# Fused graph, attention and expert network on one core: five operations moved within a round of the attention loop

## Chip, core and metric

One core of one Trainium2 chip. The metric is the time of one execution in microseconds (us), as the median of several runs; beside it there is one profiled execution, whose trace is read below.

## The reference

Input x is 128 graphs of 64 nodes with 128 features, adj 128 x 64 x 64 and a node mask. Four layers follow, each added to x after a layer normalisation of its input:

```
x = x + graph_conv(layernorm(x), adj)
x = x + attention_and_experts(layernorm(x))
x = x + masked_graph_attention(layernorm(x), adj)
x = x + shared_and_gated_experts(layernorm(x))
```

The change is in the first half of the second layer. It works on v = layernorm(x):

```
h = rmsnorm(v, ln1_w)
q, k, v' = h @ wq.T (4 heads of 32), h @ wk.T, h @ wv.T (2 heads each)
q, k     = q * cos + rotate_half(q) * sin, the same for k
att      = softmax(causal(q @ k.T / sqrt(32)))        # 64 x 64 per graph and head
x1       = v + (att @ v') @ wo.T
flat     = rmsnorm(x1, ln2_w)
logits   = flat @ router_w.T                          # 8 experts, the best 2 are taken
```

Then each of the eight experts works on the rows that chose it (silu(flat @ w1.T) * (flat @ w3.T)) @ w2.T. Everything is in 32-bit floating point.

## The kernel before

The rows (two graphs to a tile of 128) make 64 tiles. x stays in on-chip memory. There are four stages, one after the other: the graph convolution, attention with routing (`attention`), the expert products (`experts`, 136 tiles of rows picked by expert), and the last two layers in one loop (`last_round`).

`attention` treats the tiles in 16 groups of four. It is software-pipelined: `pipeline` calls `body(i, q)` once a round, for each engine, and in round i the engine does one piece of each of five or six groups: i, i-1, ..., i-5. The order of the pieces within `body` is written by hand and is the order in which the engine executes them; an engine doesn't pass an instruction that waits. Semaphores connect the engines. In what follows a round is one such turn, and odd and even are by i. Work on one group goes through these pieces, in order:

- VectorE, round i-1: statistics of the next group's rows (L662, L671). GpSimd: `roots`, the inverse roots rr (L797, L802). VectorE, round i: shift (L710), f = layernorm(x) (L750).
- ScalarE, round i: h = x * rr + shift, the normalisation (L886, four instructions, one a tile).
- round i+1: TensorE transposes h into hT_ps (L954); ScalarE copies it to hT (L852); TensorE makes the queries' and keys' product (L970) and the values' product (L979); VectorE turns them by cos and sin into turn, half and kk (L721 to L728); ScalarE copies the values to vx (L878); TensorE transposes queries (L1010, as products with the identity that add turn and half) and keys (L1014); ScalarE copies qT and kT (L893, L894).
- round i+2: TensorE scores (a mask product L929 and 64 small products L936); VectorE maximum (L700) and difference (L704); ScalarE exponential (L869).
- round i+3: TensorE transposes the exponentials (L963), ScalarE copies pT (L857), TensorE multiplies them with the values (L999, y_ps, whose last column is the sum); VectorE reciprocal (L733) and multiply to y (L736); TensorE transposes y (L1020), ScalarE copies yT (L899), TensorE makes the output product with wo (L1026); VectorE adds it to f (L766) and to x (L775); ScalarE sums squares (L906).
- round i+4: GpSimd makes r3 from them (L810, L812); TensorE transposes f (L947), ScalarE copies fT (L847) and writes flat = f * r3 (L863); TensorE makes the router's product (L990), VectorE multiplies it by r3 to lg (L742). In odd rounds VectorE then chooses the two experts of 8 tiles in a chain of 13 small instructions (`choose`, L609 to L621, with the four of f laid between) and TensorE counts ranks (L1032 to L1035), which VectorE takes over in L770.
- In even rounds VectorE computes the places (`place`, L627 to L637); GpSimd writes the rows of flat to their experts' regions in memory, eight indirect transfers a round (L826).

Accumulator memory has eight banks of 512 numbers a partition. Scores take banks 0 to 3, the values' product bank 0, qT_ps and kT_ps banks 1 and 2, lg_ps and rank_ps the upper half of bank 3, hT_ps bank 4, fT_ps bank 5, the queries' and keys' product both of these, pT_ps and y_ps banks 6 and 7, yT_ps bank 6, the output product bank 7. So the values' product waits until VectorE has taken the difference of the scores (`centred`), and the scores of odd and even rounds wait for lg (`lg_ok`) and for L770 (`rank_got`). vx has two buffers: ScalarE's copy of one group's values waits for the attention-times-values product of the group two before it (`y_done`), which runs in the same round.

The order on TensorE in a round is: scores (i-2), transposes of f (i-4), of h (i-1), of the exponentials (i-3), the queries' and keys' product and the values' product (i-1), router's product (i-4), attention-times-values (i-3), transposes of queries and keys (i-1), of y (i-3), output product (i-3), ranks. On ScalarE: fT (i-4), hT (i-1), pT (i-3), flat (i-4), exponential (i-2), vx (i-1), h (i), qT and kT (i-1), yT (i-3), squares (i-3).

Of the kernel before, what the change touches and what calls it, by code (L numbers as in the profile page):

```python
# [20 lines left out]
P = 128  # L21
# [438 lines left out]
def attention(nc, c, sem_of):  # L460
# [4 lines left out]
    with ExitStack() as ctx:  # L465
# [100 lines left out]
        def vector(eng):  # L566
# [107 lines left out]
            def body(i, q):  # L674
# [38 lines left out]
                if live(g):  # L713
# [15 lines left out]
                    m.then_inc(s.turned, 1)  # L729
                g = i - 3  # L730
# [7 lines left out]
                g = i - 4  # L738
                if live(g):
                    eng.wait_ge(s.lg_done, g + 1)  # L740
                    eng.wait_ge(s.r3_ok, 2 * g + 2)
                    eng.tensor_tensor(lg[:, tile4(g), :], lg_ps, r3[:, tile4(g)].unsqueeze(2).broadcast_to([P, GT, NE]), ALU.mult)\  # L742
                       .then_inc(s.lg_ok, 1)
# [10 lines left out]

                if live(g) and q % 2 == 1:
                    eng.wait_ge(s.lg_ok, g + 1)
                    route(g, 0, normalise)
                else:
                    for t in range(GT):
                        normalise(t)  # L760
# [74 lines left out]
        def scalar(eng):  # L835
# [5 lines left out]
            def body(i, q):  # L841
                b = q % 2
                g = i - 4
# [4 lines left out]
                g = i - 1  # L848
                if live(g):
                    eng.wait_ge(s.hT_done, g + 1)  # L850
                    need(eng, s.v_done, g - 1)
                    eng.activation(hT[:, 1 - b], hT_ps, ACT.Copy, scale=ln1[:, 0:1]).then_inc(s.hT_ok, 1)  # L852
# [6 lines left out]
                if live(g):  # L859
                    eng.wait_ge(s.r3_ok, 2 * g + 2)  # L860
                    need(eng, scattered[q], 32 * (g - q))
                    for t in range(GT):
                        m = eng.activation(flat[:, q // 2, q % 2 * GT + t, :], f[:, q, t, :], ACT.Copy,  # L863
                                           scale=r3[:, bass.ds(g * GT + t, 1)])
                    m.then_inc(s.flat_ok, 1)
                g = i - 2
# [14 lines left out]
                g = i  # L881
                if live(g):
                    eng.wait_ge(s.shift_ok, g + 1)
                    need(eng, s.hT_done, g - 1)
                    for t in range(GT):
                        m = eng.activation(h[:, b, t, :], c.x[:, bass.ds(g * GT + t, 1), :].rearrange("p a f -> p (a f)"),  # L886
                                           ACT.Identity, scale=rr[:, b, GT + t:GT + t + 1], bias=shift[:, b, t:t + 1])
                    m.then_inc(s.h_ok, 1)
# [6 lines left out]
                g = i - 3  # L895
                if live(g):
                    eng.wait_ge(s.yT_done, g + 1)
                    need(eng, s.at_done, g - 1)
                    eng.activation(yT[:, 1 - b], yT_ps, ACT.Copy).then_inc(s.yT_ok, 1)  # L899
# [12 lines left out]
        def tensor(eng):  # L912
# [6 lines left out]
            def body(i, q):  # L919
                b = q % 2  # L920
                g = i - 2
# [27 lines left out]
                g = i - 1  # L949
                if live(g):  # L950
                    eng.wait_ge(s.h_ok, g + 1)
                    need(eng, s.turned, 2 * g - 1)
                    for t in range(GT):
                        m = eng.transpose(hT_ps[:, t, :], h[:, 1 - b, t, :], c.ident[:])  # L954
                    m.then_inc(s.hT_done, 1)
# [37 lines left out]
                if live(g):  # L993
# [8 lines left out]
                    m.then_inc(s.y_done, 1)  # L1002
                g = i - 1
# [12 lines left out]
                g = i - 3  # L1016
                if live(g):
                    eng.wait_ge(s.y_ok, g + 1)
                    for t in range(GT):
                        m = eng.transpose(yT_ps[:, t, :], y[:, 1 - b, t, :], c.ident[:])  # L1020
                    m.then_inc(s.yT_done, 1)
# [888 lines left out]
```

## Time and profile before

| | us |
|---|---|
| median of 3 runs | 1060.63 |
| the three runs | 1057.6, 1060.63, 1060.8 |
| the profiled execution | 1058.89 |
| its span | 1057.1 |
| TensorE busy (matmuls) | 857.3 (81%) |
| VectorE busy | 687.4 (65%) |
| ScalarE busy | 586.1 (55%) |
| GpSimd busy | 474.6 (45%) |

In the rows PE is TensorE's matmul queue and PEld its weight loads, DVE VectorE, ACT ScalarE, POOL GpSimd. The span is that of the engines' records; the execution's own time is 1.8 us longer. Busy shares are means over four stages with different limits. The rounds of attention that this is about lie between 120 and 375 us.

### The profile page before, as it was taken

Reading aid. Unit: us, or ns where it says so; the run is one execution under the profiler, and the core shown is the slowest. Engines: PE = TensorE matmul, PEld = TensorE weight load, DVE = VectorE, ACT = ScalarE, POOL = GpSimd, SP = SyncE. Lnnn points to the kernel's source line nnn. Section 1 sums busy time; section 2 is a strip of 40 time slices with the busy share of each in tenths; the row PEclk is TensorE's granted clock in tenths of the full one; section 3 lists DMA queues with packets and bytes.
Section 4 is the critical chain, followed back from the end, with each engine's and each line's share of the span. In section 5 each row is a group of like instructions: output and inputs, shape, how many; then the busy total and the mean of one; then the engine's idle time right before and its main releaser. Section 6 shows DMA issues by size and latency. Waiting matters only on the chain.

```text
span 1057.1 us, 27066 instructions
## 1 busy us (share of the span) xinstructions
PE 857.3 (81%) x8337; PEld 717.7 (68%) x8354; DVE 687.4 (65%) x2285; ACT 586.1 (55%) x1456; POOL 474.6 (45%) x645
## 2 busy tenths in 40 slices
PE   1888587888888723999999999991369999899987
PEld 1877477777777722999999999991236565656554
DVE  2677567776787564666666666663458888778753
ACT  2557466766667411565656565661156666566653
POOL 3556311776776673912121110005676666657200
PEclk9888799998989755999999999996579999899999
DMA  9700000111111121522222222211111211111000
GB/s 236 192 2 1 1 2 2 33 37 37 38 34 38 41 68 46 132 60 80 60 79 60 60 60 60 60 53 39 40 33 39 58 45 50 38 45 49 21 20 21
DMA packets 75301, 54.63 MB, mean 52 GB/s; under 512 B 20033, under 2 KB 68365, under 8 KB 75085
## 3 DMA queue, kind: packets, MB, share of 16 engines
q1 hardware_dynamic: 62429, 29.63, 10.5%
q0 software_dynamic: 9904, 19.71, 6.5%
q10 hardware_dynamic: 2880, 4.19, 1.5%
q8 instruction: 46, 0.75, 0.3%
q14 instruction: 42, 0.34, 0.1%
HBM read 31.47 MB, written 22.02 MB: 51 GB/s over the span
## 4 chain that ended last, share of the span: by engine, by line
PE 57%; DVE 16%; issue 9%; ACT 8%; POOL 6%; DMA 3%; SPq 1%; DVEq 0%; another core or an unknown queue 0%; POOLq 0%; ACTq 0%
PE d_ps L1175 18%; PE d_ps L1183 9%; PE e_ps L1633 4%; PE e_ps L1708 3%; ACT b_h L886 2%; PE e_ps L1637 2%; PE b_ps L1026 2%; PE e_ps L1706 2%; PE b_ps L999 2%; PE d_ps L1166 2%; POOL e_got L1346 2%; PE b_ps L979 2%; POOL rows L826 2%; PE b_ps L990 2%; DVE e_st L1455 1%
## 5 line engine op out<-in xcount | busy, mean ns | idle before, releaser
L1175 PE MATMUL d_ps<-d_rT,d_ws 128*128 128x128 f32 x1632 | 208.1, 278 | 0.2
L1175 PEld LDWEIGHTS d_ps<-d_rT,d_ws 128*128 128x128 f32 x1632 | 195.4, 194 | 2.7 <-DVE d_hid L1238 2.6
L1346 POOL DMA_INDIRECT e_got<-picked,e_at x128 | 124.9, 976 | 154.4 <-SPq L1152 98.3
L826 POOL DMA_INDIRECT rows<-b_flat,b_slot x128 | 126.4, 988 | 38.3 <-issue 38.0
L1234 DVE SCALAR_TENSOR_TENSOR d_u<-d_th,d_ps 128x384 f32<-128x384 f32 x136 | 75.4, 554 | 103.4 <-ACT d_th L1213 103.4
L1183 PE MATMUL d_ps<-w,d_hid 128*128 x816 | 113.7, 276 | 0.5 <-DVE d_hid L1238 0.5
L1183 PEld LDWEIGHTS d_ps<-w,d_hid 128*128 128x128 f32 x816 | 102.4, 193 | 0.7 <-issue 0.7
L1200 ACT ACTIVATE d_y<-d_ps 128x128 f32<-128x128 f32 x136 | 37.8, 278 | 115.5 <-PE d_ps L1183 115.5
L1557 ACT ACTIVATE e_z<-x,e_shift,e_rstd 128x128 f32 (+1 forms) x128 | 52.7, 482 | 79.5 <-POOL e_shift L1340 79.5
L1238 DVE SCALAR_TENSOR_TENSOR d_hid<-d_u,d_ps 128x384 f32<-128x384 f32 x136 | 75.3, 554 | 6.6 <-PE d_ps L1175 0.5
L1553 ACT ACTIVATE e_e<-e_ps,cols 128x512 f32<-128x512 f32 x96 | 64.2, 682 | 12.2 <-PE e_ps L1637 8.4
L1128 POOL TENSOR_SCALAR masked<-masked 128x256 f32<-128x256 int32 x16 | 17.3, 1082 | 114.3 <-PE d_ps L1166 114.2
L1213 ACT ACTIVATE d_th<-d_ps 128x384 f32<-128x384 f32 x136 | 66.8, 491 | 2.9 <-PE d_ps L1175 1.5
L1207 ACT ACTIVATE d_ws<-w 128x341 f32 x136 | 66.3, 488 | 0.0
L1166 PE MATMUL d_ps<-tab,d_rows 128*128 128x128 f32 x136 | 38.5, 283 | 32.3 <-DMA d_rows<-rows 29.0
L1393 DVE SCALAR_TENSOR_TENSOR x<-e_got,weight,x 128x128 f32<-128x128 f32 (+1 forms) x128 | 36.8, 349 | 42.1 <-DMA e_got<-picked,e_at 37.4
L1633 PE MATMUL e_ps<-e_z2T,eW 128*128 128x512 f32 x128 | 61.0, 599 | 0.0
L1205 ACT ACTIVATE d_rT<-d_ps,cols 128x128 f32<-128x128 f32 x136 | 49.4, 363 | 17.2 <-PE d_ps L1166 17.2
L1229 DVE COPY d_ws<-w 128x341 f32 x136 | 47.8, 352 | 12.8 <-issue 12.8
L1633 PEld LDWEIGHTS e_ps<-e_z2T,eW 128*128 128x128 f32 x128 | 24.5, 191 | 30.8 <-issue 30.6
L1166 PEld LDWEIGHTS d_ps<-tab,d_rows 128*128 128x128 f32 x136 | 19.6, 144 | 35.7 <-DMA d_rows<-rows 29.3
L1708 PE MATMUL e_ps<-eW,e_e2g 128*128 128x128 f32 x256 | 42.0, 290 | 0.0
(293 smaller groups left out, 2020.3 us busy)
## 6 DMA issues: line engine op xcount, KB each, us to landing
d_rows<-rows SPq DMA_DIRECT2D x136, 64.0 KB, 1.8
picked<-d_y SPq DMA_DIRECT2D x136, 64.0 KB, 1.6
out<-x SPq DMA_DIRECT2D x16, 256.0 KB, 2.4
w<-in_w SPq DMA_DIRECT2D x1, 2728.0 KB
rows<-b_flat,b_slot POOLq DMA_INDIRECT x128, 2.2
masked<-in_nodemask POOLq DMA_DIRECT2D x16, 128.0 KB, 3.4
e_got<-picked,e_at POOLq DMA_INDIRECT x128, 2.5
adj<-in_adj SPq DMA_DIRECT2D x8, 128.0 KB, 9.5
```

Of the source, the lines that this page charges most:

```text
L826: eng.indirect_dma_start(c.dram["rows"], bass.IndirectOffsetOnAxis(ap=slot[:, par, k, t:t + 1], axis=0), flat[:, par, t, :], None).then_in ...
L1166: eng.transpose(rT_ps[1 - b], rows[:, (q - 1) % U, :], c.ident[:]).then_inc(s.rT_done, 1)
L1175: m = eng.matmul(out[:, cols], ws[:, b, k, cols], rT[:, b], start=True, stop=True)
L1183: m = eng.matmul(y_ps[1 - b], hid[:, 1 - b, n * P:n * P + P], c.w2[:, bass.ds(e, 1), n, :].rearrange("p a f -> p (a f)"), start=(n == 0), ...
L1207: eng.activation(ws[:, 1 - b, 0, 0:HID], c.w13[:, bass.ds(e, 1), 0, :].rearrange("p a h -> p (a h)"), ACT.Copy)\
L1213: eng.activation(th[:, b], a_ps[b], ACT.Tanh, scale=0.5).then_inc(s.th_ok, 1)
L1234: eng.scalar_tensor_tensor(u[:, b], th[:, b], 1.0, a_ps[b], ALU.add, ALU.mult).then_inc(s.u_ok, 1)
L1238: eng.scalar_tensor_tensor(hid[:, b], u[:, b], 0.5, b_ps[b], ALU.mult, ALU.mult).then_inc(s.hid_ok, 1)
L1346: eng.indirect_dma_start(got[:, q, k, t, :], None, c.dram["picked"], bass.IndirectOffsetOnAxis(ap=at[:, q, k, t:t + 1], axis=0)).then_inc( ...
L1553: return eng.activation(out, in_, ACT.Relu, bias=bias)
L1633: eng.matmul(e1_ps[e], c.eW1[:, e, :], z2T[:], start=True, stop=True).then_inc(s.e1_done, 1)
L1708: eng.matmul(out_ps[:, t, :], e2g[:, k, cols], c.eW3[:, k, :], start=False, stop=False)
```

## The change

Five pieces are moved within `body`; their instructions and waits are unchanged. On TensorE the transposes of h go to the head of the round, ahead of the scores, and those of y ahead of those of the queries and keys. On ScalarE the copy of hT goes ahead of that of fT, the normalisation h ahead of the exponential and of the copy of the values, and the copy of yT ahead of those of qT and kT. On VectorE the router's multiply (lg) goes ahead of the reciprocal and multiply that make y. The other stages are as they were.

```diff
--- before.py
+++ after.py
@@ -727,6 +727,12 @@
                     for a in range(2):
                         m = eng.tensor_tensor(kk[:, :, :, a], k1, k2, ALU.add)
                     m.then_inc(s.turned, 1)
+                g = i - 4
+                if live(g):
+                    eng.wait_ge(s.lg_done, g + 1)
+                    eng.wait_ge(s.r3_ok, 2 * g + 2)
+                    eng.tensor_tensor(lg[:, tile4(g), :], lg_ps, r3[:, tile4(g)].unsqueeze(2).broadcast_to([P, GT, NE]), ALU.mult)\
+                       .then_inc(s.lg_ok, 1)
                 g = i - 3
                 if live(g):
                     eng.wait_ge(s.y_done, g + 1)
@@ -735,12 +741,6 @@
                     need(eng, s.yT_done, g - 1)
                     eng.tensor_tensor(y[:, 1 - b].rearrange("p (k t) (a d) -> p k (t a) d", k=2, d=HD), y_ps[:, :, :, 0:HD],
                                       rcp[:].unsqueeze(3).broadcast_to([P, 2, 2 * H, HD]), ALU.mult).then_inc(s.y_ok, 1)
-                g = i - 4
-                if live(g):
-                    eng.wait_ge(s.lg_done, g + 1)
-                    eng.wait_ge(s.r3_ok, 2 * g + 2)
-                    eng.tensor_tensor(lg[:, tile4(g), :], lg_ps, r3[:, tile4(g)].unsqueeze(2).broadcast_to([P, GT, NE]), ALU.mult)\
-                       .then_inc(s.lg_ok, 1)
                 if live(i):
                     need(eng, s.flat_ok, i - 3)
                     need(eng, s.fT_done, i - 3)
@@ -752,6 +752,7 @@
                         if t == GT - 1:
                             m.then_inc(s.f_ok, 1)
 
+                g = i - 4
                 if live(g) and q % 2 == 1:
                     eng.wait_ge(s.lg_ok, g + 1)
                     route(g, 0, normalise)
@@ -840,16 +841,16 @@
 
             def body(i, q):
                 b = q % 2
+                g = i - 1
+                if live(g):
+                    eng.wait_ge(s.hT_done, g + 1)
+                    need(eng, s.v_done, g - 1)
+                    eng.activation(hT[:, 1 - b], hT_ps, ACT.Copy, scale=ln1[:, 0:1]).then_inc(s.hT_ok, 1)
                 g = i - 4
                 if live(g):
                     eng.wait_ge(s.fT_done, g + 1)
                     need(eng, s.lg_done, g - 1)
                     eng.activation(fT[:, b], fT_ps, ACT.Copy, scale=c.ln2).then_inc(s.fT_ok, 1)
-                g = i - 1
-                if live(g):
-                    eng.wait_ge(s.hT_done, g + 1)
-                    need(eng, s.v_done, g - 1)
-                    eng.activation(hT[:, 1 - b], hT_ps, ACT.Copy, scale=ln1[:, 0:1]).then_inc(s.hT_ok, 1)
                 g = i - 3
                 if live(g):
                     eng.wait_ge(s.pT_done, g + 1)
@@ -863,6 +864,14 @@
                         m = eng.activation(flat[:, q // 2, q % 2 * GT + t, :], f[:, q, t, :], ACT.Copy,
                                            scale=r3[:, bass.ds(g * GT + t, 1)])
                     m.then_inc(s.flat_ok, 1)
+                g = i
+                if live(g):
+                    eng.wait_ge(s.shift_ok, g + 1)
+                    need(eng, s.hT_done, g - 1)
+                    for t in range(GT):
+                        m = eng.activation(h[:, b, t, :], c.x[:, bass.ds(g * GT + t, 1), :].rearrange("p a f -> p (a f)"),
+                                           ACT.Identity, scale=rr[:, b, GT + t:GT + t + 1], bias=shift[:, b, t:t + 1])
+                    m.then_inc(s.h_ok, 1)
                 g = i - 2
                 if live(g):
                     eng.wait_ge(s.centred, 2 * g + 2)
@@ -878,25 +887,17 @@
                         m = eng.activation(vx[r, 1 - b, :, :, k, 0:HD],
                                            v_ps[r].rearrange("p t j (g e) -> p (t j) g e", g=KV), ACT.Copy)
                     m.then_inc(s.v_ok, 1)
-                g = i
-                if live(g):
-                    eng.wait_ge(s.shift_ok, g + 1)
-                    need(eng, s.hT_done, g - 1)
-                    for t in range(GT):
-                        m = eng.activation(h[:, b, t, :], c.x[:, bass.ds(g * GT + t, 1), :].rearrange("p a f -> p (a f)"),
-                                           ACT.Identity, scale=rr[:, b, GT + t:GT + t + 1], bias=shift[:, b, t:t + 1])
-                    m.then_inc(s.h_ok, 1)
+                g = i - 3
+                if live(g):
+                    eng.wait_ge(s.yT_done, g + 1)
+                    need(eng, s.at_done, g - 1)
+                    eng.activation(yT[:, 1 - b], yT_ps, ACT.Copy).then_inc(s.yT_ok, 1)
                 g = i - 1
                 if live(g):
                     eng.wait_ge(s.qkT_done, g + 1)
                     need(eng, s.s_done, g - 1)
                     eng.activation(qT[:, 1 - b], qT_ps, ACT.Copy)
                     eng.activation(kT[:, 1 - b], kT_ps, ACT.Copy).then_inc(s.qkT_ok, 1)
-                g = i - 3
-                if live(g):
-                    eng.wait_ge(s.yT_done, g + 1)
-                    need(eng, s.at_done, g - 1)
-                    eng.activation(yT[:, 1 - b], yT_ps, ACT.Copy).then_inc(s.yT_ok, 1)
                 g = i - 3
                 if live(g):
                     eng.wait_ge(s.x1_ok, g + 1)
@@ -918,6 +919,13 @@
 
             def body(i, q):
                 b = q % 2
+                g = i - 1
+                if live(g):
+                    eng.wait_ge(s.h_ok, g + 1)
+                    need(eng, s.turned, 2 * g - 1)
+                    for t in range(GT):
+                        m = eng.transpose(hT_ps[:, t, :], h[:, 1 - b, t, :], c.ident[:])
+                    m.then_inc(s.hT_done, 1)
                 g = i - 2
                 if live(g):
                     eng.wait_ge(s.v_ok, g + 1)
@@ -946,13 +954,6 @@
                     for t in range(GT):
                         m = eng.transpose(fT_ps[:, t, :], f[:, q, t, :], c.ident[:])
                     m.then_inc(s.fT_done, 1)
-                g = i - 1
-                if live(g):
-                    eng.wait_ge(s.h_ok, g + 1)
-                    need(eng, s.turned, 2 * g - 1)
-                    for t in range(GT):
-                        m = eng.transpose(hT_ps[:, t, :], h[:, 1 - b, t, :], c.ident[:])
-                    m.then_inc(s.hT_done, 1)
                 g = i - 3
                 if live(g):
                     eng.wait_ge(s.e_ok, g + 1)
@@ -1000,6 +1001,12 @@
                                                pT[:, 1 - b, t, k, N * j:N * j + N], vx[:, 1 - b, 2 * t + j, k],
                                                start=True, stop=True)
                     m.then_inc(s.y_done, 1)
+                g = i - 3
+                if live(g):
+                    eng.wait_ge(s.y_ok, g + 1)
+                    for t in range(GT):
+                        m = eng.transpose(yT_ps[:, t, :], y[:, 1 - b, t, :], c.ident[:])
+                    m.then_inc(s.yT_done, 1)
                 g = i - 1
                 if live(g):
 
@@ -1013,12 +1020,6 @@
                     for t in range(GT):
                         m = eng.transpose(kT_ps[:, t * P:t * P + P], kk[:, t].rearrange("p k a d -> p (k a d)"), c.ident[:])
                     m.then_inc(s.qkT_done, 1)
-                g = i - 3
-                if live(g):
-                    eng.wait_ge(s.y_ok, g + 1)
-                    for t in range(GT):
-                        m = eng.transpose(yT_ps[:, t, :], y[:, 1 - b, t, :], c.ident[:])
-                    m.then_inc(s.yT_done, 1)
                 g = i - 3
                 if live(g):
                     eng.wait_ge(s.yT_ok, g + 1)
```

## Rows read from the trace of the kernel before

**Rows 1.** Busy time by stage: length, PE, PEld, DVE, ACT, POOL, granted clock, DMA share, GB/s.

```profile
153.46:349.51 196.05, 163.60 (x2603) 146.92 (x2603) 144.95 (x436) 129.20 (x321) 122.29 (x136) 0.97 0.10 31
```

**Rows 2.** Chain that ended last, rounds 3 to 16: start, us, engine, what, line.

```profile
153.46 1.17 PE b_ps L1026 x8
...
212.16 1.17 PE b_ps L1026 x8
...
227.65 1.17 PE b_ps L1026 x8
...
241.94 1.17 PE b_ps L1026 x8
...
259.50 1.17 PE b_ps L1026 x8
...
273.78 1.17 PE b_ps L1026 x8
...
349.51 1.17 PE b_ps L1026 x8
```

**Rows 3.** List of waits, 120 to 395 us: total, times, longest.

```profile
PE b_ps L1026 <- ACT b_yT L899: 25.8, 16, 1.8
```

**Rows 4.** Timeline, TensorE and VectorE, round 11: start, us, engine, line.

```profile
265.87 1.15 PE L979 MATMUL b_ps<-wv,b_hT 128*64 128x64 f32 x32 [0.40 <-DVE b_s_sb L704]
...
269.08 0.30 PEld L1010 LDWEIGHTS b_ps<-tab,b_turn 128*128 128x128 f32 x2
...
269.48 0.69 DVE L736 TENSOR_TENSOR b_y<-b_ps,b_rcp 128x512 f32<-128x512 f32 x1
```

**Rows 5.** Timeline, ScalarE, round 11, in brackets the idle time before and its releaser.

```profile
269.24 1.22 ACT L878 ACTIVATE b_vx<-b_ps 64x512 f32<-64x512 f32 x2 [2.24 <-PE b_ps L999]
...
270.49 1.65 ACT L886 ACTIVATE b_h<-x,b_shift,b_rr 128x128 f32<-128x128 f32 x4
...
272.16 0.60 ACT L893 ACTIVATE b_qT<-b_ps 128x512 f32<-128x512 f32 x1
...
273.13 0.60 ACT L899 ACTIVATE b_yT<-b_ps 128x512 f32<-128x512 f32 x1
```

**Rows 6.** Timeline, round 17: y's multiply and yT's transposes.

```profile
357.47 0.69 DVE L736 TENSOR_TENSOR b_y<-b_ps,b_rcp 128x512 f32<-128x512 f32 x1
...
358.21 1.12 PE L1020 MATMUL b_ps<-tab,b_y 128*128 128x128 f32 x4 [1.08 <-DVE b_y L736]
```

**Rows 7.** Timeline, TensorE's weight loads, round 9: queries' and keys' transposes.

```profile
237.23 0.30 PEld L1010 LDWEIGHTS b_ps<-tab,b_turn 128*128 128x128 f32 x2
...
239.45 0.47 PEld L1020 LDWEIGHTS b_ps<-tab,b_y 128*128 128x128 f32 x4
```

**Rows 8.** Timeline, round 9 into 10: router's last step, addition, scores.

```profile
242.24 0.25 DVE L621 TENSOR_TENSOR b_ra<-o 128x64 f32<-128x64 f32 x1
...
243.13 0.69 DVE L766 TENSOR_TENSOR b_f<-b_ps,b_f 128x512 f32<-128x512 f32 x1 [0.64 <-PE b_ps L1026]
...
244.22 1.01 PE L929 MATMUL b_ps<-b_causal,b_ident 128*128 128x256 bf16 x4 [0.88 <-DVE b_rank L770]
```

**Rows 9.** Timeline, VectorE, round 2.

```profile
136.68 0.96 DVE L721 TENSOR_TENSOR b_turn<-b_ps,tab 128x768 f32<-128x768 f32 x1 [0.38 <-PE b_ps L970]
```

**Rows 10.** Timeline, GpSimd, near the end of the row writes.

```profile
385.71 0.96 POOL L826 DMA_INDIRECT rows<-b_flat,b_slot  x1 [0.30 <-DVE b_slot L637]
```

**Rows 11.** Granted clock of TensorE: window, length, busy, clock, DMA share, GB/s.

```profile
244.00:246.00 2.00, 1.78 (x59) 0.50 0.14 41
...
304.00:306.00 2.00, 1.12 (x18) 0.79 0.21 66
```

**Rows 12.** Timeline, GpSimd, rounds 9 and 10.

```profile
231.05 0.19 POOL L810 TENSOR_SCALAR b_var<-b_ssq 128x4 f32<-128x4 f32 x1 [1.54 <-ACT b_junk L906]
...
243.50 0.96 POOL L826 DMA_INDIRECT rows<-b_flat,b_slot  x1 [0.30 <-issue]
...
245.34 0.31 POOL L810 TENSOR_SCALAR b_var<-b_ssq 128x4 f32<-128x4 f32 x1 [0.88 <-ACT b_junk L906]
```

## The prediction, made before the changed kernel had run

> **What bounds the kernel now.** The profiled execution took 1058.89 us (its span 1057.1), 1.74 below the median of 1060.63. I read first the windows by stage: the attention loop, from the first output product (L1026, called "the product" here) to that of round 16, takes 196.05 us, and no engine fills it; TensorE is busy 163.6, VectorE 145, ScalarE 129, GpSimd 122 [rows 1]. So the loop is a chain through several engines. The chain of waits shows its period: products start at 153.46, ..., 349.51, that is 13 intervals [rows 2]. They alternate: 14.28 us after a product of an even round (259.50 to 273.78) and 15.49 after one of an odd round (212.16 to 227.65), where VectorE has the router's steps to do as well. The list of waits names what ends last before the product: TensorE waits 16 times, 25.8 us in all, for ScalarE's copy of yT [rows 3].
>
> The timeline of one even interval shows the ring. Product at 259.50; VectorE adds, takes statistics, maximum and difference of the scores; TensorE's values product waits for the difference (L704) and starts at 265.87; router and attention-times-values products follow, and the queries' transposes start at 269.08 [rows 4]. From there ScalarE sets the end: it waits 2.24 us for TensorE before the values' copy (269.24), then does the normalisation h (270.49, 1.65), qT (272.16), kT and only then yT (273.13, 0.60), which releases the next product at 273.78 [rows 2, 5]. That stretch, 269.08 to 273.78, is 4.70 us. The reader should see two idlers in it: ScalarE idle before it, and h standing in the queue ahead of three copies.
>
> **The change part by part.** No instruction is added or removed; each edit moves one.
>
> *yT transposes and copy ahead (the large term).* VectorE's y is ready at 269.48 + 0.69 = 270.17 [rows 4]. A transpose that waits for y starts 0.05 after it (358.16 to 358.21 in a round where nothing else is there) [rows 6]. So TensorE now stands still from 269.08 to 270.22, a new wait of 1.14 us, behind which the 20 queries' and keys' transposes are queued. Those 20 take 2.22 us (237.23 to 239.45), 0.111 each [rows 7]; with the four of yT it is 2.66. The product is next in the queue at 270.22 + 2.66 = 272.88. ScalarE's yT copy is not in the way: yT is done about 0.6 after 270.22, the copy takes 0.60, and it ends near 271.5, under the queries' transposes. The product starts 273.78 - 272.88 = 0.90 us earlier. The bounds: if what goes is only the longest wait that the list shows for the product, 1.8 [rows 3], the gain is 1.8 - 1.14 = 0.66; if y were ready without any wait, the product would stand at 269.08 + 2.66 and the gain be 2.04. I take 0.90, since it comes from start times in one round.
>
> *qT and kT copies behind yT.* The copies start 0.49 apart (272.16, then two more to 273.13) and the second lasts 0.60 [rows 5], so they end 1.09 after their start, which is some 0.2 after the product's. The scores need them 1.3 after the product's start. On TensorE the product (8 at 0.111, 0.89) and now the next group's four transposes (0.44) lie ahead of the scores, 1.33. So they are just covered. Without that cover each round would pay up to 0.44. I cost it at nothing.
>
> *h ahead of the exponential.* Its input, shift, is on VectorE right behind the difference, the thing that the exponential waits for, so h waits for nothing new; 1.65 us move into the place where ScalarE idles 2.24 [rows 5]. Behind it the exponential ends 1.65 later, but its reader is the next round's transposes. This edit alone takes qT and kT out from behind h (qkT is done near 269.08 + 2.22 + 0.27 = 271.57, and the copy starts at 272.16), worth 0.5 at most; after the first edit it is what keeps ScalarE free at 271. If it were missing, yT's copy would wait for h until 272.14. I count it inside the 0.90.
>
> *hT transposes ahead of the scores, hT copy ahead of fT.* 0.44 of TensorE moves to a place where it waits anyway. In odd rounds the scores wait for rank (0.88 at 244.22) [rows 8], and the four transposes go under that. The copy of hT comes a copy earlier, and the queries' product with it, but the values' product still waits for VectorE's difference (0.40 now) [rows 4], which only grows by what is gained. Nothing in the steady round; something in the filling rounds, below.
>
> *The router's multiply ahead of y on VectorE.* 0.18 us at a place where VectorE idles some 0.7 before the reciprocal. Its inputs are there: the router's product is issued before the attention-times-values product. In odd rounds this starts the router's steps 0.2 to 0.27 earlier. That matters: the last of them, L621, ends at 242.49, and the addition that the product releases starts at 243.13, 0.64 of slack [rows 8]. The product comes 0.90 earlier, the steps 0.25: 0.64 - 0.90 + 0.25 = about 0. The rank products, which wait for L621, come a little late, and I charge 0.1 for each of the 6 odd intervals.
>
> *Filling rounds.* The first product is reached through three rounds in which h(1) stands between copies and VectorE waits 0.38 for the queries' product (136.68) [rows 9]. Following the order by hand: 0.12 in round 1, 0.43 and 0.30 in rounds 2 and 3 as hT comes earlier, then 0.38 at the first yT. Sum 1.2, between 0.4 and 1.7.
>
> *Sum.* 1.2 + 13 x 0.90 - 6 x 0.1 = 12.3 us, by which round 16's product comes earlier. The last two rounds have no queries and don't change. What follows them is GpSimd's row writes: the write at 385.71 had only 0.30 of idle time before it, which VectorE's slots ended [rows 10], so the chain through the engines and GpSimd's own queue arrive together. Both started from round 16, so both shift by the same 12.3, and so does everything behind.
>
> *The clock.* TensorE's granted clock is 0.97 on the mean of the loop [rows 1]; it is full but for two places, where it falls to 0.50 at 244 and again after 304 [rows 11], the first time within the product's waits, the 1.8 before it and the 0.88 for rank behind it. The interval from 241.94 to 259.50 is 17.56 instead of 15.49: 2.07 us for one fall [rows 2]. The change removes the 1.8 before the product, and fills most of the 0.88; it brings 1.14 at another place, followed by 3.5 us of work without a wait. I take both falls as gone: 2 x 2.07 = 4.1 more. With them kept it is 0. [...]
>
> **Rivals.**
>
> (a) *Forecast*: 12.3 + 4.1 = 16.4. The profiled execution would be 1042.5; against the median 1044.2. I say 1044. Chance 0.50; own range 1041 to 1047.
>
> (b) *The ring shortens, the clock still falls twice*: 12.3, so 1048.3. Why not: the waits that stood before both falls go. Why: other waits of the same size had none, so something else may decide. 0.25.
>
> (c) *GpSimd becomes the bound.* From L810 at 231.05 to the end of its eighth row write at 243.50 + 0.96 it works 13.41 us, then idles 0.88 [rows 12]. The new even interval is 14.28 - 0.90 = 13.38. So GpSimd is late by some 0.03 to 0.1 there, and has 1 us or so back in the odd one (14.7). It decides only if its round grows by 0.6; then the even intervals keep their length, 6 x 0.9 = 5.4 goes, and the gain is 7 to 11: 1050 to 1054. 0.12.
>
> (d) *Nothing*: the 1.14 is larger than I think (y held up by the router's multiply waiting for r3), and takes the gain: 1060. For that y would have to come 0.9 later each round. GpSimd begins on r3 3.4 after the product (227.65 to 231.05), and y's multiply runs 10.0 after it (259.50 to 269.48) [rows 2, 4, 12], so r3 has 6.6 us. 0.05.
>
> (e) *Slower through the clock.* The new 1.14 and the longer wait before the values' product, both in every round, let the clock fall in many rounds instead of two. Each fall is 2.07; 13 would cost 11 x 2.07 = 22.8 more, so 22.8 - 12.3 = 10.5 slower, 1071. It decides from the eighth fall (12.3/2.07 = 6 more than now). Against it: today's waits per round are longer in sum. 0.04.
>
> (f) *More than forecast*: later stages shift against the falls of the clock, or the filling rounds give more: 1036 to 1040. 0.04.
>
> **The numbers.** Predicted 1044, the likeliest. Range 1039 to 1053, which leaves out (d), (e), half of (f) and the upper end of (c), and takes in that the runs before lie 3 us apart. About 0.3% (3.2 us) can be told from no change. Faster: (a), (b), (c), (f) = 0.91, and a little of (d); same 0.05, slower 0.04.
>
> **What would show it.** In the trace after: TensorE's wait for b_yT at L1026 gone from the list of waits, one for b_y at L1020 of about 1.1 us 16 times; products 13.4 and 14.7 apart; ScalarE's h starting right behind flat and its wait before vx down from 2.24 to 0.5; no granted clock of 0.50 between the first product and round 16's. Wrong would be: L1020 waiting over 2 us, a wait for ScalarE's kT copy at L929 in even rounds over 0.3, GpSimd without idle before L810 and ScalarE waiting for b_r at L863, or more clock falls.

## The result, and the profile after

The median is 1045.14 us (1041.45 to 1048.91 in 4 runs) against 1060.72 (1057.6 to 1061.48): ratio 0.9878, 95% interval 0.9844 to 0.9913, so 1.2% faster and clear of the noise. 1044 was forecast, 1039 to 1053 the range. The profiled execution took 1048.91, its span 1047.0 against 1057.1, so it is one of the long ones.

First the chain of waits of one even interval (start, us, engine and line). The output product ("the product", now L1027) is followed by the next one after 13.34:

```profile
255.38 0.91 PE b_ps L1027 x8
...
261.44 0.04 issue
261.49 1.15 PE b_ps L980 x32
262.64 0.99 PE b_ps L991 x8
263.63 1.15 PE b_ps L1000 x32
264.78 0.02 issue
264.80 0.27 DVE b_rcp L739
265.07 0.02 issue
265.10 0.70 DVE b_y L742
265.80 0.05 issue
265.85 0.66 PE b_ps L1008 x4
266.50 1.79 PE b_ps L1017 x16
268.29 0.44 PE b_ps L1021 x4
268.73 0.91 PE b_ps L1027 x8
```

It is the chain that was forecast: VectorE's difference ends, the values' product starts at once (261.49), the router's and the attention-times-values products follow, then reciprocal and y, TensorE's transposes of y at 265.85, 0.05 after y, then the 20 transposes of queries and keys, then the product. ScalarE is not in it any more. 255.22 to 268.56 (matmul starts) answers to 259.50 to 273.78 in [rows 2]. The list of waits says the same, and answers to [rows 3]:

```profile
PE b_ps L1008 <- DVE b_y L742: 17.6, 16, 1.4
...
PE b_ps L1027 <- ACT b_yT L894: 1.4, 2, 0.7
```

The 25.8 us in 16 times before the product are 1.4 in 2 now, and the wait has gone to the transposes of y, 17.6 in 16. ScalarE in the same interval (idle time before, in brackets), to be held against [rows 5]:

```profile
261.68 1.63 ACT L872 ACTIVATE b_h<-x,b_shift,b_rr 128x128 f32<-128x128 f32 x4
...
264.86 1.21 ACT L887 ACTIVATE b_vx<-b_ps 64x512 f32<-64x512 f32 x2 [0.61 <-PE b_ps L1000]
266.54 0.60 ACT L894 ACTIVATE b_yT<-b_ps 128x512 f32<-128x512 f32 x1 [0.47 <-PE b_ps L1008]
268.76 0.60 ACT L899 ACTIVATE b_qT<-b_ps 128x512 f32<-128x512 f32 x1 [1.63 <-PE b_ps L1021]
```

h runs at 261.68, before the values' copy, whose wait is 0.61 instead of 2.24; yT's copy ends at 267.14, 1.4 before the product needs it. In the odd round the router's last step, the addition, the ranks and the scores are, against [rows 8]:

```profile
269.44 0.23 DVE L621 TENSOR_TENSOR b_ra<-o 128x64 f32<-128x64 f32 x1
...
269.66 0.69 DVE L767 TENSOR_TENSOR b_f<-b_ps,b_f 128x512 f32<-128x512 f32 x1
...
269.72 0.20 PE L1033 MATMUL b_ps<-b_m,low 128*128 128x64 bf16 x1
...
270.74 0.60 PE L937 MATMUL b_ps<-b_causal,b_ident 128*128 128x256 bf16 x4
```

The addition had 0.64 of idle time before it and has none: VectorE runs into it straight from L621. The scores start 2.18 after the product (2.28 before, at 244.22).

So the order did what it should. TensorE's clock did not. In what follows a fall is a stretch in which the clock granted to TensorE is 0.50, the lower of its two levels (1.2 instead of 2.4 GHz). These are windows of TensorE (length, busy, granted clock, DMA share, GB/s), against [rows 11]:

```profile
138.00:142.00 4.00, 4.00 (x21) 0.57 0.00 0
220.00:224.00 4.00, 3.62 (x18) 0.57 0.23 70
248.00:252.00 4.00, 2.92 (x36) 0.50 0.16 49
280.00:284.00 4.00, 2.94 (x14) 0.50 0.19 59
```

Between 130 us and round 16's product it falls to 0.50 four times, not twice: once in the filling rounds and in three odd intervals. It also falls at another place. In the kernel before both falls begin 1.6 to 1.8 us behind the product; here the three in the loop begin 9.6, 9.8 and 11.8 behind it, near the new wait. Two of them begin before that wait: the attention-times-values product (L1000) of round 10 already takes 2.04 instead of the 1.21 that it takes at full clock, and the wait for y comes after it.

```profile
245.52 1.15 PE L980 MATMUL b_ps<-wv,b_hT 128*64 128x64 f32 x32 [0.87 <-DVE b_s_sb L704]
...
247.59 2.04 PE L1000 MATMUL b_ps<-b_vx,b_pT 128*64 128x66 f32 x32
250.71 1.12 PE L1008 MATMUL b_ps<-tab,b_y 128*128 128x128 f32 x4 [1.08 <-DVE b_y L742]
```

GpSimd's last row write, behind which the next stage begins, starts at 399.27 (408.34 before):

```profile
399.27 0.96 POOL L827 DMA_INDIRECT rows<-b_flat,b_slot  x1 [0.31 <-issue]
```

Start-to-start times of the product, all kernels, from the timelines. "Loop" is from round 3's product to round 16's; falls are intervals in it that hold a fall of the clock. Odd is the interval without a fall that starts in round 5, 7, 9, 11 or 13: there are five of these, not six, since round 15's is shorter (14.68 before). Median is of all runs of a kernel, the loop and the falls are of its one profile.

| kernel | even | odd | loop | falls | median |
|---|---|---|---|---|---|
| before | 14.29 | 15.48 | 196.05 | 2 | 1060.72 |
| changed | 13.34 | 14.54 | 187.23 | 3 | 1045.14 |
| changed, second profile | 13.34 | 14.55 | 183.58 | 2 | 1047.04 |
| e1 yT ahead | 13.38 | 14.81 | 187.42 | 3 | 1048.48 |
| e2 yT on TensorE only | 15.27 | 16.46 | 207.74 | 2 | 1070.46 |
| e3 h only | 13.73 | 14.94 | 187.03 | 2 | 1048.44 |
| e4 hT only | 14.28 | none | 197.02 | 5 | 1055.95 |
| e5 split | 12.45 | 14.55 | 174.19 | 0 | 1035.11 |
| e6 y late | 13.94 | none | 195.59 | 5 | 1061.99 |
| e7 more on GpSimd | 13.35 | 14.55 | 184.60 | 1 | 1051.57 |
| e8 changed, filled | 13.34 | 14.55 | 180.38 | 0 | 1043.87 |
| e9 before, filled | 14.29 | 15.48 | 191.97 | 0 | 1054.06 |
| e10 split more | 12.24 | 14.54 | 174.35 | 1 | 1033.54 |
| e11 lg back | 13.34 | 14.83 | 190.54 | 4 | 1048.75 |

The medians of the kernel before beside them were 1058.43 (e1 to e4), 1058.52 (e5 to e7 and the second profile), 1058.77 (e8 to e10) and 1055.56 (e11).

Of the 30 falls in these loops 29 are in odd intervals (the other is in e2, round 6). How much one costs goes with its length: the mean clock of the interval is 0.80 or 0.81 where it cost 2.0 to 2.6 us, and 0.89 or 0.90 where it cost 0.8 to 1.7 (e4 is left out, which has no odd interval to compare with).

### The profile page after: what moved, and what is told of

The parts are those of the page before. It is cut to its first block, busy times and chain, and to the rows that moved or that the text cites. A ratio compares the mean times of both kernels' runs of the same rounds, so it can differ in the third digit from the quotient of the medians.

```text
span 1047.0 us, 27082 instructions
## 1 busy us (share of the span) xinstructions
PE 854.8 (82%) x8353; PEld 713.3 (68%) x8354; DVE 687.0 (66%) x2285; ACT 585.4 (56%) x1456; POOL 475.0 (45%) x645
## 4 chain that ended last, share of the span: by engine, by line
PE 61%; DVE 17%; POOL 8%; issue 7%; ACT 3%; DMA 3%; SPq 1%; DVEq 0%; ACTq 0%; POOLq 0%
PE d_ps L1176 18%; PE d_ps L1184 9%; PE e_ps L1634 5%; POOL rows L827 4%; PE b_ps L1017 3%; PE e_ps L1638 3%; PE e_ps L1709 3%; PE e_ps L1707 2%; PE d_ps L1167 2%; PE b_ps L1000 2%; DVE b_mx L700 2%; DVE e_st L1456 1%; PE b_ps L980 1%; DVE b_s_sb L704 1%; POOL e_got L1347 1%
```

## The experiments

Line numbers are each kernel's own. The edits are shown shortened: `...` stands for arguments, and a line such as `g = i - 2: scores` names a piece that stays where it is.

**Parts of the change by themselves.** e1 is the kernel before with yT ahead on both engines:

```diff
  # tensor
+ g = i - 3: wait y_ok; eng.transpose(yT_ps[:, t, :], y[:, 1 - b, t, :], c.ident[:])
  g = i - 1: queries' and keys' transposes
- g = i - 3: wait y_ok; eng.transpose(yT_ps[:, t, :], ...)
  # scalar
+ g = i - 3: eng.activation(yT[:, 1 - b], yT_ps, ACT.Copy)
  g = i - 1: eng.activation(qT[:, 1 - b], qT_ps, ACT.Copy); the same for kT
- g = i - 3: eng.activation(yT[:, 1 - b], yT_ps, ACT.Copy)
```

> The kernel before with one part of the change: the transposes of y ahead of those of queries and keys on TensorE, and the copy of yT ahead of qT and kT on ScalarE. h stays behind the values' copy. Theory (the ring closes over y, yT, its copy and the output product; h only has to be out of the way): the copy of yT then starts when h ends, about 3.1 us after the attention-times-values product, still before TensorE is through the queries' and keys' transposes at 3.8. Even intervals between output products 13.3 to 13.4 us at full clock, odd ones about 14.6, as in the changed kernel; median 1044 to 1050. Rival (what gave the time is h, which stood in front of the copies): intervals stay at 14.3 and 15.5, median 1060.

Measured: 13.38 and 14.81, ratio 0.9898 (0.9837 to 0.996). The theory holds: with h still behind the values' copy the even interval is within 0.04 of the changed kernel's. The odd one is 0.2 longer than expected; the router's multiply is still behind y here, and e11 shows that this is what it costs.

e2 is the tensor part of this diff alone; ScalarE still copies qT, kT, yT.

> The kernel before with the transposes of y ahead of those of queries and keys on TensorE alone; ScalarE still copies qT and kT before yT. Theory: the output product now waits for three copies that start only when the 24 transposes are done: 1.14 wait + 2.66 + 0.2 + 0.49 + 0.49 + 0.60 = about 5.4 us after the attention-times-values product instead of 4.70, so intervals 0.7 longer (15.0 and 16.2), 13 x 0.7 = 9 us slower, 1068 to 1072. Rival (TensorE's order is what matters, the copies are hidden): 0.9 shorter, 1048.

Measured: 15.27 and 16.46, 1.0 longer each where 0.7 was expected; ratio 1.0123 (1.0086 to 1.0161). Half of the edit is a loss, and the timeline shows it: qT's copy starts when the keys' transposes are done, yT's is third, and the product waits 1.66 for it.

```profile
249.18 0.60 ACT L893 ACTIVATE b_qT<-b_ps 128x512 f32<-128x512 f32 x1 [1.02 <-PE b_ps L1020]
...
250.15 0.61 ACT L899 ACTIVATE b_yT<-b_ps 128x512 f32<-128x512 f32 x1
...
250.80 1.16 PE L1026 MATMUL b_ps<-wo,b_yT 128*128 128x128 f32 x8 [1.66 <-ACT b_yT L899]
```

e3 moves only h.

```diff
  # scalar
+ g = i: wait shift_ok; eng.activation(h[:, b, t, :], ..., ACT.Identity, ...)
  g = i - 2: exponential
  g = i - 1: copy of the values to vx
- g = i: wait shift_ok; eng.activation(h[:, b, t, :], ...)
```

> The kernel before with only the normalisation h moved ahead of the exponential on ScalarE. Theory: qT's copy starts when its transposes are done (2.5 after the attention-times-values product) and no longer after h (3.1), so the output product comes 0.5 earlier: intervals 13.8 and 15.0, 13 x 0.5 + 1 in the filling rounds = 7.5 us, median 1051 to 1055. Rival (h is the whole gain): 13.3 and 14.5, 1045. Other rival (h hidden already): 1060.

Measured: 13.73 and 14.94, 0.55 shorter; ratio 0.9904 (0.9869 to 0.9939). The intervals are as expected, the median of 1048.44 is not: it lies 2.6 below the range. In the profile the loop is 9.0 shorter, of which 2.4 is the clock, since its two falls cost 0.8 each and not 2. qT's copy now waits for its transposes and no longer stands behind h, and the product waits 1.23:

```profile
236.40 0.60 ACT L893 ACTIVATE b_qT<-b_ps 128x512 f32<-128x512 f32 x1 [1.15 <-PE b_ps L1014]
...
237.37 0.60 ACT L899 ACTIVATE b_yT<-b_ps 128x512 f32<-128x512 f32 x1
...
238.03 1.16 PE L1026 MATMUL b_ps<-wo,b_yT 128*128 128x128 f32 x8 [1.23 <-ACT b_yT L899]
```

e4 moves only hT's transposes and copy.

```diff
  # tensor
+ g = i - 1: eng.transpose(hT_ps[:, t, :], h[:, 1 - b, t, :], c.ident[:])
  g = i - 2: scores; g = i - 4: transposes of f
- g = i - 1: eng.transpose(hT_ps[:, t, :], ...)
  # scalar
+ g = i - 1: eng.activation(hT[:, 1 - b], hT_ps, ACT.Copy, ...)
  g = i - 4: eng.activation(fT[:, b], fT_ps, ACT.Copy, ...)
- g = i - 1: eng.activation(hT[:, 1 - b], ...)
```

> The kernel before with only the transposes of h moved ahead of the scores on TensorE and the copy of hT ahead of that of fT on ScalarE. Theory: the values' product waits for VectorE's difference of the scores, not for hT, so the steady intervals stay at 14.3 and 15.5 (within 0.1); the first three rounds may give up to 1 us; median 1058 to 1061. Rival (an earlier hT shortens the ring): intervals 0.4 shorter, 1055.

Measured: even 14.28, as forecast; all five odd intervals held a fall of the clock, so there is no clean odd one. Ratio 0.9973 (0.9951 to 0.9995), so 2.5 us by the medians, where at most 1 was expected: a miss. Part of it is in the filling rounds, the first product stood at 152.03, 1.4 earlier; where the rest comes from stays open, and so does the length of an odd interval at full clock.

e11 takes the router's multiply back behind y in the changed kernel.

```diff
- g = i - 4: eng.tensor_tensor(lg[:, tile4(g), :], lg_ps, r3..., ALU.mult).then_inc(s.lg_ok, 1)
  g = i - 3: reciprocal and multiply to y
+ g = i - 4: eng.tensor_tensor(lg[:, tile4(g), :], ...)
```

> The changed kernel with the one edit on VectorE taken back: the router's multiply stands behind y again. Theory (in odd rounds the router's steps end just when the addition starts, so they set the odd interval if they start later): even intervals stay at 13.34, odd ones at full clock become 14.7 to 14.8 instead of 14.54, 6 x 0.2 = 1.2 us, median 1045 to 1049. Rival (the edit does nothing): 14.54.

Measured: even 13.34, the one odd interval at full clock 14.83, 0.28 over the changed kernel's 14.55. e1, which also has the multiply behind y, has 14.80 and 14.81. The small edit works, in odd rounds alone: there VectorE's router steps set the interval. Against the kernel before beside it the median gains 6.8 us, where the changed kernel gained 15.6 and 11.5; five times 0.28 is 1.4 of the gap, the profile has four falls, and the rest stays open.

**Is the new wait on the ring?** e6 doubles y's multiply:

```diff
+ eng.tensor_tensor(spare[:, 1 - b]..., y_ps[...], rcp..., ALU.mult)
  eng.tensor_tensor(y[:, 1 - b]..., y_ps[...], rcp..., ALU.mult).then_inc(s.y_ok, 1)
```

> The changed kernel with a second multiply of y's size on VectorE (into a spare tile, 0.61 to 0.69 us) before the one that makes y. Theory (the new wait for y at the transposes is on the ring): TensorE waits 1.75 instead of 1.14, every interval 0.6 longer, 13.95 and 15.15, 8 us over the changed kernel, 1053. Rival (there is slack on the way from y to the product): intervals 13.3 to 13.5, 1045 to 1047.

Measured: even 13.94, 0.60 longer, and the idle time of the transposes 1.68 instead of 1.08:

```profile
210.75 0.66 PE L1011 MATMUL b_ps<-tab,b_y 128*128 128x128 f32 x4 [1.68 <-DVE b_y L745]
```

But the median is 1061.99, 15 to 17 above the changed kernel's two and not 8: 5 of 5 odd intervals held a fall, each 1.4 to 1.7 over 14.55 + 0.6. No odd one at full clock is left, so that the odd interval grows by the same 0.60 is not shown.

**The clock.** The changed kernel was profiled again.

> The changed kernel once more, for a second profile beside the others on one chip. Theory (the order of the round sets intervals at full clock; the places where TensorE's clock falls are set by something that is not in the order): 13.34 and 14.54 again wherever the clock is full, falls of the clock at other rounds or in another number than in the first profile, times between 1041 and 1049. Rival (the falls belong to the new order): three falls in the loop at the same rounds, 7, 9 and 11.

Measured: the same intervals to 0.01, falls in the filling rounds and in the intervals of rounds 7 and 13 (7, 9 and 11 the first time), both 11.8 behind the product, six runs of 1042.36 to 1048.02, ratio 0.9888 (0.9854 to 0.9922). Then e8 fills TensorE's new wait with work that nobody reads:

```diff
+ for _ in range(16):
+     eng.matmul(ps[:, 1, 0:96], c.ones16[:], c.low16[:, 0:96], start=True, stop=True)
  eng.wait_ge(s.y_ok, g + 1)
```

> The changed kernel with 16 small products whose result nobody reads (into a bank that the queries' transposes overwrite next) on TensorE in its new wait for y; no instruction that does work is moved. Theory (the ring sets the intervals, the falls of the clock depend on TensorE's waits in the round): 13.34 and 14.54 as before, with no fall of the clock between the first output product and round 16's, so 1039 to 1043 in nearly all runs. Rival (the falls don't hang on this wait): one to three falls as in the two profiles of the changed kernel, runs spread over 1041 to 1049.

e9 does it in the kernel before, ahead of the wait for yT's copy.

```diff
+ for _ in range(32):
+     eng.matmul(ps[:, 7, 0:96], c.ones16[:], c.low16[:, 0:96], start=True, stop=True)
  eng.wait_ge(s.yT_ok, g + 1)
```

> The kernel before with 32 such small products on TensorE in its wait for the copy of yT, ahead of the output product. Theory: intervals 14.3 and 15.5 as before at full clock, no falls in the loop, 1054 to 1056; the difference to the changed kernel with the same filling is then the order alone, 12 to 14 us. Rival: the same falls as in the kernel before, 1058 to 1060.

The filling takes 0.85 and 1.52 us, in the waits; what remains of them is 0.29 and 0.42 (e8, then e9):

```profile
219.72 0.85 PE L1007 MATMUL b_ps<-low,ones 128*128 128x96 bf16 x16
220.87 0.66 PE L1010 MATMUL b_ps<-tab,b_y 128*128 128x128 f32 x4 [0.29 <-DVE b_y L742]
```

```profile
209.96 1.52 PE L1025 MATMUL b_ps<-low,ones 128*128 128x96 bf16 x32
211.91 1.16 PE L1028 MATMUL b_ps<-wo,b_yT 128*128 128x128 f32 x8 [0.42 <-ACT b_yT L899]
```

The granted clock is 1.00 over the whole loop in both (in the changed kernel's two profiles it is 0.95 and 0.98 on the mean), and the intervals are those of the unfilled kernels at full clock:

```profile
154.12:334.50 180.38, 167.44 (x2812) 1.00 0.11 34
```

```profile
153.20:345.17 191.97, 176.30 (x3019) 1.00 0.11 32
```

The runs of e8 lie within 1041.87 and 1044.72, and e9's median is 4.7 below the kernel before. This pair gives the order alone: loop 191.97 - 180.38 = 11.59 us. (Their medians are only 10.2 apart, where 12 to 14 was expected, and e8's is 0.9 above its range. In their profiles e8 begins the loop's first transposes 2.2 later, at 123.66 against 121.49, and takes 3.5 longer from the last row write to the end of the span, 648.4 against 644.9; neither lies where the two differ, and what causes them stays open. So the loop shows 11.59 for the order, and the whole execution 10.2.)

**The next bound.** e5 puts 8 of the 20 transposes into the wait:

```diff
+ if live(i - 1): queries(i - 1, (0, 1))      # qT tiles 0 and 1
  yT transposes
+ if live(i - 1): queries(i - 1, (2, 3)); keys' transposes
```

> The changed kernel with the queries' transposes of tiles 0 and 1 (8 of 24 TensorE instructions, 0.89 us) put into the new wait for y, ahead of y's transposes. Simple theory (the ring is all there is): the output product comes 0.89 us earlier each round, even intervals 12.45, odd 13.65, a pair 26.1 instead of 27.88, 11 us faster than the changed kernel, 1034. Theory of the next bound: GpSimd works 13.4 a round and waits 0.5 for VectorE's moments in one round of two, so a pair can't be under 27.3, and in odd rounds VectorE's router steps end just when the addition starts today, so the odd interval keeps its length; a pair 27.2 to 27.5, 3 us faster than the changed kernel, 1039 to 1043.

Measured: even 12.45, the 0.89 to the hundredth; odd 14.55, unchanged; no fall in the loop; median 1035.11, ratio 0.979 (0.9758 to 0.9821), 10 below the changed kernel's first median and 12 below its second, taken beside it. Neither theory had it whole: the median is near the simple one's 1034, but the odd interval kept its length as in the other, and a pair takes 27.0. The order gives 6.2 of it (loop 174.19 against e8's 180.38, both without a fall); much of the rest is the clock. In the odd round the product is early (230.02) and VectorE's addition starts only when L621 is through:

```profile
228.20 0.66 PE L1019 MATMUL b_ps<-tab,b_y 128*128 128x128 f32 x4
...
230.02 1.06 PE L1032 MATMUL b_ps<-wo,b_yT 128*128 128x128 f32 x8
...
231.81 0.23 DVE L621 TENSOR_TENSOR b_ra<-o 128x64 f32<-128x64 f32 x1
231.95 0.68 DVE L767 TENSOR_TENSOR b_f<-b_ps,b_f 128x512 f32<-128x512 f32 x1
...
232.09 0.20 PE L1038 MATMUL b_ps<-b_m,low 128*128 128x64 bf16 x1 [1.01 <-DVE b_ra L621]
```

GpSimd has no idle time between its eighth write and the next L811:

```profile
220.38 0.96 POOL L827 DMA_INDIRECT rows<-b_flat,b_slot  x1 [0.30 <-issue]
221.41 0.19 POOL L811 TENSOR_SCALAR b_var<-b_ssq 128x4 f32<-128x4 f32 x1
...
233.97 0.96 POOL L827 DMA_INDIRECT rows<-b_flat,b_slot  x1 [0.30 <-issue]
235.00 0.19 POOL L811 TENSOR_SCALAR b_var<-b_ssq 128x4 f32<-128x4 f32 x1
```

e7 gives GpSimd a second power of 1.04 us a round in the changed kernel.

```diff
+ eng.tensor_tensor(spare[:, b], var3[:, b], c.minus_half[:, 0:GT], ALU.pow)
  eng.tensor_tensor(r3[:, tile4(g)], var3[:, b], c.minus_half[:, 0:GT], ALU.pow).then_inc(s.r3_ok, 1)
```

> The changed kernel with a second power of r3's size on GpSimd (into a spare tile, 1.04 us) before r3. Theory (GpSimd has no more than 0.1 us to spare in a pair of rounds beyond its waits): its round becomes 14.45, a pair 29.4 instead of 27.88, 6 x 1.5 = 9 us in the loop and 3 to 5 at the end, where GpSimd's row writes are the bound: 1056 to 1060. Rival (GpSimd is far from being the bound in the loop): only the end, 1048 to 1050, pairs within 0.2 of 27.9.

Measured: 13.35 and 14.55 until round 10; then 13.82, 15.19 and 14.51, where ScalarE waits for r3:

```profile
259.31 1.28 ACT L866 ACTIVATE b_flat<-b_f,b_r 128x128 f32<-128x128 f32 x4 [2.89 <-POOL b_r L815]
...
274.49 1.28 ACT L866 ACTIVATE b_flat<-b_f,b_r 128x128 f32<-128x128 f32 x4 [3.41 <-POOL b_r L815]
```

So GpSimd is the bound there, but only after it has used up what it had to spare in five rounds: its L812 starts 3.3 us behind the product in round 5 and 5.9 behind it in round 10. The loop is 4.2 longer than e8's, a fall of the clock included, and not 9, and the median of 1051.57 lies between the two ranges that were given.

e10 puts two of the keys' transposes into e5's wait as well.

```diff
  queries(g, (0, 1))
+ eng.wait_ge(s.turned, 2 * g + 2)
+ for t in (0, 1): eng.transpose(kT_ps[:, t * P:t * P + P], kk[:, t]..., c.ident[:])
```

> The split kernel (queries' transposes of two tiles in the wait for y) with two of the keys' transposes in the wait as well, 0.22 us more of it filled. Simple theory (the ring): even intervals 12.23, odd 14.55, 1.3 us faster than the split kernel. Theory of the next bound (GpSimd has run without idle time in the split kernel, VectorE's router steps set the odd interval): a pair stays at 26.9 to 27.0 and the median within 1 us of 1035.

Measured: even 12.24, odd 14.54, median 1033.54, ratio 0.9773 (0.9747 to 0.9799). The simple theory gave the intervals, and the 1.6 between the medians of e5 and e10 is near its 1.3, though the runs overlap (1033.67 to 1036.91 and 1031.94 to 1035.97). GpSimd's rounds, from L811 to L811, are 13.42 and 13.38, without a break; two of them are 26.8, the pair of intervals 26.8 too:

```profile
208.73 0.19 POOL L811 TENSOR_SCALAR b_var<-b_ssq 128x4 f32<-128x4 f32 x1
...
222.15 0.19 POOL L811 TENSOR_SCALAR b_var<-b_ssq 128x4 f32<-128x4 f32 x1
...
235.53 0.19 POOL L811 TENSOR_SCALAR b_var<-b_ssq 128x4 f32<-128x4 f32 x1
```

This is the fastest kernel of the study. VectorE still sets the odd round, and GpSimd's work is now as long as the pair. But nothing shows that GpSimd sets the time: its L811 starts 5.19 behind the product in round 7 and again in round 9, so it does not fall behind, and in the whole loop only one instruction waits for it, 0.6 once. The floor of 27.3 that I had given was too high by 0.5: GpSimd's wait for the moments, which it counted in, is not there in these rounds.

## Why the prediction was right, and where not

- *yT ahead, 0.90 a round*: 0.95 measured in even intervals, 0.94 in odd ones. The new wait was forecast at 1.14 and the transposes 0.05 after y; the weight loads' idle time is 1.22, the matmuls' 1.08, and 0.05 was exact.
- *h, inside the 0.90*: confirmed. Alone it is worth 0.55, a little over the 0.5 that was said to be the most (the start times given with it, 271.57 and 272.16, make 0.59); with yT ahead it is worth nearly nothing (e1, 13.38).
- *qT and kT covered*: confirmed in even rounds (no wait for kT at the scores' 256.65).
- *Router's multiply and the 0.1 a odd round*: the odd interval shrank by 0.94, so no 0.1 was lost. Without the edit it would have been 0.28 longer (e11). There are five such intervals, not six.
- *Filling rounds, 1.2*: from the first transposes of h to the first product it is 31.71 us in e9 and 30.46 in e8, 1.25. In the changed kernel's profile it is 32.09, because a fall of the clock lies in it.
- *The order, 12.3 together*: 11.59 + 1.25 = 12.8 in the profiles of e9 and e8; their medians differ by 10.2.
- *The end*: round 16's product 8.64 earlier, the last row write 9.07. That the row writes shift with the loop held, within 0.4.
- *The clock, 4.1 more*: this is the step that failed. "I take both falls as gone" is wrong in both profiles of the changed kernel: 3 and 2 falls in the loop and one in the filling rounds. What it said of the old place is borne out, since no fall begins right behind the product any more. What it put at nothing is the new place: all five falls in the loop begin 9.6 to 11.8 us behind the product. That the new wait alone put them there is not shown: in e4, which does not have it and moves only hT, the five begin 9.8 to 10.0 behind. In the first profile the falls cost 187.23 - 180.38 = 6.9 in the loop and 1.6 before it, where the kernel before had paid 196.05 - 191.97 = 4.1. The price of a fall, 2.07, was right for the kernel before; in the new order it is 1.6 to 2.6. The traces thus show rival (b), the shorter ring with the falls kept (1048.3), rather than the forecast's way to 1044. Rival (e), that the wait for y lets the clock fall in more rounds, is what e6 shows, with five falls in five; the changed kernel stands between.

The profiled execution was forecast at 1042.5 and took 1048.91. It gained 10.0, the order's 12.8 less 4.4 for the clock, and 1.6 elsewhere (1.0 of it behind the row writes). The median gained 15.6, close to 16.4 (11.5 in the second set of runs, 1047.04 against 1058.52), with the clock's part unexplained run by run: only profiled executions show where it falls. The four runs, 1041.45, 1042.49, 1047.8 and 1048.91, may be executions with few and with more falls, and the filled kernel's narrow 1041.9 to 1044.7 fits that. It is not shown: their mean granted clocks over the whole execution are 0.928, 0.926, 0.928 and 0.921, so 1041.45 and 1047.8 have the same. So the number was met partly by luck: the order gave 0.5 more than forecast, and the clock less.

What decides when the clock falls stays open. It is not the length of one wait: it stayed full through most of the waits of 1.8 in the kernel before. It is not the sum of a round's waits either, as rival (e) had it: an odd interval before held 0.88, 0.34 and 1.78 of waits on TensorE and fell in 2 of 5, one of the changed kernel holds 0.23, 0.74 and 1.08 and fell in 3 and 2 of 5. It has to do with TensorE's waits: filling one of them ended the falls in the loop in the profiles of e8 and e9, and there was none in e5, whose wait was filled with useful work; but e10 had one. "TensorE: Matmul & The Clock Gate" of the Trainium skill, section "HAM oscillation — how this bites in real kernels", tells of a kernel whose TensorE waits for a DMA after each burst of about 2 us, longer than the burst, and starts every next burst at the lower clock. The filled pair agrees in that waits are part of it, with 4.1 and 6.9 us in the loops given back; but no wait of TensorE in these loops was longer than 1.8 us and most of them cost no clock, so the section does not account for these falls.

GpSimd as the bound, rival (c), did not come true in the changed kernel; e7 shows how near it was, since 1.04 us more a round made GpSimd the bound after five rounds.

## What to carry to other kernels

Where a chain closes over several in-order engines, move both ends of a hand-over together: the transposes ahead without their copy cost 1.0 us a round, with it they gained 0.95. Fill the new wait with pieces of what was passed over, as long as the copy behind it stays covered; that was worth nearly as much again in the even rounds (0.89), and nothing in the odd ones. And read a gain of some us from the intervals at full clock, not from one profile's span.

## What had not been expected of the hardware

Sixteen small bf16 products (128x96, 0.85 us together), whose result nobody reads, in a wait of 1.1 us went with a granted clock of 1.00 over 180 us in the one profile taken, where the same kernel without them had 0.95 and 0.98 in its two, with 3 and 2 falls to 0.50. One fall cost between 0.8 (e3, 15.77 for 14.94) and 2.6 us (the changed kernel, 17.17 for 14.54), by its length and by the part of the round that it slows.
